# Eight residual slots for the first output projection, two of them loaded during the attention

## What was changed

Eight slots take the place of four. Tiles j % 8 = 0 and 1 use the third quarter's columns of rows 0 to 7 of `QP` (free when the third chunk's sums of squares have been taken), 2 to 5 the old slots, 6 and 7 the last quarter's columns (free one reduction after the first add). Tiles 0 and 1 are loaded inside the attention, right behind the third chunk's transposes, 2 to 5 after the last score as before, 6 and 7 behind the first store, the later ones in pairs, five and six tiles ahead. In the `QP` slots a partition holds a tile as four pieces of 256 f32. Semaphores for loads and stores now count pairs of tiles. The transposes of the last chunk are issued behind tile 4 and no longer tile 5, the last load of the quantiser behind tile 6, and its last turn behind tile 15 inside the loop.

```diff
--- before.py
+++ after.py
@@ -453,6 +453,9 @@
         for c in range(1, 4):
             if n == quants(unit_end(c, 8)):
                 sp_y0(k, s, c - 1)
+                if c == 3:
+                    sp_wo_load(k, 0)
+                    sp_wo_load(k, 1)
         sp_qload(k, q, n + 3)
         sp_qturn(k, q, n)
         if n:
@@ -947,10 +950,10 @@
 def dve_wo(k, s):
     for j in range(NT):
         k.ve.wait_ge(s.mm, j + 1)
-        k.ve.wait_ge(k.ld4[j % 4], 16 * (j // 4 + 1))
+        k.ve.wait_ge(k.ld4[j // 2 % 4], 32 * (j // 8 + 1))
         for oc in range(2):
-            x = k.XWO[:, j % 4, 512 * oc:512 * oc + 512]
-            add = k.ve.tensor_tensor(x, x, k.psA[:, 2 * (j % 2) + oc, :], op=ALU.add)
+            x = xwo(k, j)[:, 2 * oc:2 * oc + 2, :]
+            add = k.ve.tensor_tensor(x, x, k.psA[:, 2 * (j % 2) + oc, :].rearrange("p (a b) -> p a b", a=2), op=ALU.add)
         add.then_inc(s.add, 1)
         if j == 0:
             dve_ms0(k, k.s_att, 3, 3)
@@ -962,34 +965,52 @@
         k.qm += 1
 
 
-def sp_wo_load(k):
-    k.sy.wait_ge(k.s_att.sc, len(steps0()))
-    for j in range(4):
-        k.sy.dma_start(out=k.XWO[:, j, :], in_=k.xr[:, j, :]).then_inc(k.ld4[j], 16)
+def xwo(k, j):
+    s = j % 8
+    if s < 2:
+        return k.QPF[:, 4 * s:4 * s + 4, 512:768]
+    if s < 6:
+        return k.XWO[:, s - 2, :].rearrange("p (a b) -> p a b", a=4)
+    return k.QPF[:, 4 * s - 24:4 * s - 20, 768:1024]
+
+
+def sp_wo_load(k, j):
+    if j == 0:
+        k.sy.wait_ge(k.s_att.ms, 12)
+    elif j == 2:
+        k.sy.wait_ge(k.s_att.sc, len(steps0()))
+    elif j == 6:
+        k.sy.wait_ge(k.s_att.ms, 16)
+    elif j >= 8:
+        k.sy.wait_ge(k.st[j // 2 % 4], 32)
+    k.sy.dma_start(out=xwo(k, j), in_=k.xr[:, j, :].rearrange("p (a b) -> p a b", a=4)).then_inc(k.ld4[j // 2 % 4], 16)
 
 
 def sp_wo(k, s):
     sy = k.sy
+    for j in range(2, 6):
+        sp_wo_load(k, j)
     for j in range(NT):
         sy.wait_ge(s.add, j + 1)
-        sy.dma_start(out=k.x1r[:, j, :], in_=k.XWO[:, j % 4, :]).then_inc(k.st[j % 4], 16)
-        if 2 <= j < NT - 2:
-            sy.wait_ge(k.st[(j + 2) % 4], 16 * ((j + 2) // 4))
-            sy.dma_start(out=k.XWO[:, (j + 2) % 4, :], in_=k.xr[:, j + 2, :]).then_inc(k.ld4[(j + 2) % 4], 16)
-        if j == 5:
+        sy.dma_start(out=k.x1r[:, j, :].rearrange("p (a b) -> p a b", a=4), in_=xwo(k, j)).then_inc(k.st[j // 2 % 4], 16)
+        if j == 0:
+            sp_wo_load(k, 6)
+            sp_wo_load(k, 7)
+        if j >= 3 and j % 2 and j < 10:
+            sp_wo_load(k, j + 5)
+            sp_wo_load(k, j + 6)
+        if j == 4:
             sp_y0(k, k.s_att, 3)
         n = quants(NS0) + (j - 6) // 3
-        if j in (6, 9, 12):
-            if n + 3 < NQ:
-                sp_qload(k, k.q, n + 3)
+        if j == 6:
+            sp_qload(k, k.q, NQ - 1)
+        if j >= 6 and j % 3 == 0 and n < NQ:
             sp_qturn(k, k.q, n)
             sp_qstore(k, k.q, n - 1)
-    sp_qturn(k, k.q, NQ - 1)
-    sp_qstore(k, k.q, NQ - 2)
     sp_qstore(k, k.q, NQ - 1)
     sp_qend(k, k.q)
     for b in range(4):
-        sy.wait_ge(k.st[b], 16 * 4)
+        sy.wait_ge(k.st[b], 64)
 
 
 
@@ -2097,7 +2118,6 @@
     sp_proj(k, k.s_prj)
     k.meet(sy)
     sp_q(k, k.q, k.s_att)
-    sp_wo_load(k)
     sp_wo(k, k.s_wo)
     sp_ffn(k, k.s_ffn)
     k.meet(sy)
@@ -2184,6 +2204,7 @@
     k.R0, k.MS0, k.RST0 = ar.f32(2, 4), ar.f32(2, 4, 16), ar.f32(2, 4, 16)
     ar.off = 30720
     k.QP = ar.bf(16, T)
+    k.QPF = ar.th[:, 30720:30720 + 16 * T].bitcast(F32).rearrange("p (a b) -> p a b", a=16)
     XT0 = [ar.th[:, o:o + 2 * D].bitcast(F32) for o in
            [63488 + 2 * D * j for j in range(11)] + [8 * T + 2 * D * j for j in range(5)]]
     k.LNJ = ar.th[:, 26624:30720].bitcast(F32).rearrange("p (a b) -> p a b", a=2)
```

## The program it belongs to

```python
# x: (2048, 1024) f32 per core
xn = _layernorm(x)
# layer 0: attention with 16 heads, 4 key heads, causal, two softmaxes
y = rms_normed(softmax(q1 @ k1.T) @ v - lam * softmax(q2 @ k2.T) @ v)   # (2048, 1024)
x = x + y @ Wout.T + _L0_ffn_ref(xn, w_gate, w_up, w_down)   # fp4 quantised inputs and weights
# layer 1: linear attention and a two-deep local-attention network, added in the same way
```

## Baseline

| what | value |
|---|---|
| time, median of 3 | 3028.06 us (3025.18 to 3028.39) |
| time of the profiled execution | 3028.96 us |
| its span on the slowest core | 3027.4 us (cores: 3016.0 to 3027.4) |
| TensorE busy | 2620.3 us, 87% |
| VectorE busy | 1655.1 us, 55% |
| ScalarE busy | 1428.0 us, 47% |
| GpSimd busy | 355.0 us, 12% |
| output projection on TensorE | 841.5 to 936.0 us of the span |

### One profiled run, no edit

The page is one execution under the profiler, slowest core; times in us unless marked ns, Lnnn a source line. Parts: engine busy times, 40 slices in busy tenths (PEclk is TensorE's granted clock), DMA queues, the critical chain, the costliest instruction groups (busy, mean ns, idle before and its releaser), DMA issues.

```text
span 3027.4 us, 46618 instructions; the slowest of 8 cores (3016.0 to 3027.4 us)
## 1 busy us (share of the span) xinstructions
PE 2620.3 (87%) x17064; PEld 1287.2 (43%) x17064; DVE 1655.1 (55%) x1934; ACT 1428.0 (47%) x1822; POOL 355.0 (12%) x234
## 2 busy tenths in 40 slices
PE   3977777777769979988999878999999886999998
PEld 2434444444423434444544533444444442444444
DVE  7868998899966873785347262212216544221223
ACT  5689899999911212221358844101106865110110
POOL 0001223223231230221100000000000000000000
PEclk8988877888889999999999888999999898999999
DMA  7331348667688553444831114413443013431434
GB/s 191 59 80 44 78 112 171 151 141 172 146 222 240 152 117 101 122 73 78 151 54 20 24 21 70 73 28 53 69 70 57 12 19 55 76 55 22 77 89 158
DMA packets 325037, 280.21 MB, mean 93 GB/s; under 512 B 261584, under 2 KB 270032, under 8 KB 322256
## 3 DMA queue, kind: packets, MB, share of 16 engines
q1 hardware_dynamic: 289952, 180.74, 24.6%
q0 software_dynamic: 34864, 96.48, 17.2%
HBM read 252.39 MB, written 42.47 MB: 97 GB/s over the span
## 4 chain that ended last, share of the span: by engine, by line
PE 54%; ACT 13%; DVE 12%; DVEq 10%; issue 5%; DMA 3%; SPq 2%; ACTq 1%; POOL 0%; POOLq 0%
PE psA L1798 19%; PE psB L1819 10%; ACT ARENA L790 4%; PE psA L1561 3%; PE psA L1100 3%; ACT ARENA L1712 3%; DVEq L355 2%; DVEq L391 2%; PE psA L1765 2%; PE psA L1574 2%; PE psA L572 2%; DVEq L1233 1%; DVE QBUF L1228 1%; DVE QBUF L1234 1%; PE psB L1100 1%
## 5 line engine op out<-in xcount | busy, mean ns | idle before, releaser
L1798 PE MATMUL psA<-QBUF,ARENA 128*128 128x512 bf16 x2752 | 600.1, 381 | 20.6 <-DVE ARENA L1947 20.3
L790 ACT ACTIVATE ARENA<-psA 128x1024 bf16<-128x1024 f32 x544 | 530.8, 1037 | 46.4 <-PE psA L717 18.0
L1798 PEld LDWEIGHTS psA<-QBUF,ARENA 128*128 128x128 bf16 x2752 | 270.1, 98 | 350.7 <-issue 30.4
L1891 ACT ACTIVATE ARENA<-psA,B1GC 128x512 bf16<-128x512 f32 x168 | 115.2, 687 | 612.0 <-PE psA L1798 612.0
L1947 DVE SCALAR_TENSOR_TENSOR ARENA<-psA,B1AC,ARENA 128x512 bf16<-128x512 f32 (+1 forms) x176 | 131.9, 750 | 477.0 <-ACT ARENA L1891 468.3
L706 PE MATMUL psA<-ARENA 64*128 64x512 bf16 x896 | 204.0, 445 | 132.4 <-ACT ARENA L790 121.5
L1819 PE MATMUL psB<-ARENA 128*128 128x512 bf16 x1408 | 306.3, 379 | 0.0
L750 PE MATMUL psB<-ARENA 128*128 128x65 bf16 x4352 | 259.2, 209 | 14.0 <-DVE ARENA L817 13.3
L750 PEld LDWEIGHTS psB<-ARENA 128*128 128x128 bf16 x4352 | 202.0, 107 | 129.2 <-issue 123.9
L421 POOL TENSOR_TENSOR ARENA<-ARENA,QBUF 128x2048 bf16<-128x2048 bf16 (+1 forms) x42 | 151.4, 3606 | 593.2 <-DVE ARENA L392 593.2
L1819 PEld LDWEIGHTS psB<-ARENA 128*128 128x128 bf16 x1408 | 137.3, 98 | 163.6
(11 more groups left out here) (304 smaller groups left out, 3888.0 us busy)
## 6 DMA issues: line engine op xcount, KB each, us to landing
ARENA<-w POOLq DMA_DIRECT2D x84, 512.0 KB, 6.2
ARENA<-x_in SPq DMA_DIRECT2D x32, 512.0 KB, 8.9
x_s<-ARENA SPq DMA_DIRECT2D x32, 512.0 KB, 3.4
ARENA<-x_s SPq DMA_DIRECT2D x32, 512.0 KB, 4.9
QBUF<-wg SPq DMA_DIRECT2D x22, 512.0 KB, 5.5
QBUF<-wu SPq DMA_DIRECT2D x22, 512.0 KB, 5.1
ARENA<-wqgT_s POOLq DMA_DIRECT2D x10, 1024.0 KB, 6.6
ARENA<-wquT_s POOLq DMA_DIRECT2D x10, 1024.0 KB, 9.3
```

Of the source, the lines that this page charges most:

```text
L790: e.activation(k.U0[:, i % 4, :, :], k.psA[:, b:b + 2, :], AF.Exp).then_inc(s.ex, 1)
L1798: mm = t.matmul(k.psA[:, 2 * (st % 2) + ag, :], k.W1S[:, n % 4, ag, ic, :], k.XH[:, ic, c:c + 512], start=(ic == 0), stop=(ic == 7))
L1891: e.activation(k.GH[:, st % 2, :], k.psA[:, 2 * (st % 2) + 1, :], AF.Gelu, bias=k.B1GC[:, hc:hc + 1]).then_inc(s.ge, 1)
```

## Expected

The prediction took residual loads to bound the output projection. The opening's 10 us and 6 to 8 us from steadier later loads end the stage some 16 us earlier: 3012 us, range 3001 to 3024.

## On the chip

Change in run time: -0.37%.

The changed kernel takes 0.9963 of before (95% interval 0.9950 to 0.9976). On the 3028.06 us of before that is 3016.9 us, 11.2 us less (7.3 to 15.1). The forecast was 3012 us, 16 us less, with a range of 3001 to 3024.

What follows compares the result with a forecast made beforehand.

Steps and rivals of the forecast that it cites:

- the loads bound the stage: Output projection: residual loads bound it; VectorE waited 41.3 us for them and TensorE 29.0 us for VectorE's adds.
- its gain is carried: Behind the output projection: all of the wait is on the path, as the next stage is a TensorE stage.
- The ceiling of 45 us: Output projection: 102 us for 256 matmuls that would take 57 at the pace of the first 32; at most 45.
- The opening: Start of the output projection: tiles 0 and 1 are there with their products, the 11.65 us stall shrinks; 10 us gained.
- The steadier part: Later projection tiles: loads issued five tiles ahead hide their latency; 6 to 8 us more, as DMA engines are full.
- the two sources that the prediction named for this part: Later projection tiles: DMA gaps that close and a granted clock above 0.76 to 0.83, chiefly giving the 6 to 8 us.
- the full engines: From 880 to 945 us: DMA engines 90% to 105% busy, 17.7 MB in 65 us; eight slots remove no byte.
- The feared cost of 1 KB pieces: Projection loads and stores: DMA a fifth slower, some 13 us added, 3035 us; chance of slower by over 0.2%: 0.04.

## Looking back

### Why the prediction was right or wrong

**The main cause.** The change made the kernel 11.2 us faster (ratio 0.9963, 0.9950 to 0.9976) because residual tiles no longer came so late for VectorE's adds: its wait for them fell from 41.3 to 6.1 us on one core, and the projection went from 92.4 to 82.2 us on the median core. The gain has two halves there. TensorE stood about 5 us less, and its matmuls ran about 5 us faster (64.6 to 59.6 us busy), at a mean granted clock of 0.90 and no longer 0.84 on the core shown. That the steadier supply raised the clock is likely and not shown by a run of its own. With tiles 0 and 1 loaded behind the last score instead, and all else kept, the kernel took 0.9988 of before. So by the whole the loads during the attention are worth 7.6 us and the eight slots alone 3.6, give or take some 5; by the projection (86.7 us) they are worth 3 to 4.5 and 5.7. Which of the two is the larger is not settled.

**That the loads bound the stage and that its gain is carried: right.** The next stage's first matmul that needs the last add starts 12.3 us earlier on that core, the projection is 10.2 us shorter on the median core, and the whole is 11.2 us shorter. No loss in a later stage shows.

**The ceiling of 45 us: read too high.** The prediction took the 102 us from 841.5 to 943.45 as the projection's. The timeline of before shows matmuls of the next stage in them:

```profile
936.03 1.89 PE L1147 MATMUL psB<-ARENA 128*128 128x512 bf16 x8
937.76 1.89 PE L1150 MATMUL psB<-ARENA 128*128 128x512 bf16 x8
939.49 1.89 PE L1147 MATMUL psB<-ARENA 128*128 128x512 bf16 x8
941.21 1.89 PE L1150 MATMUL psB<-ARENA 128*128 128x512 bf16 x8
```

These 32 matmuls are work that has to be done anyway. The projection itself took some 95 us on that core, against 57 at the opening pace, so some 38 us could be had: 29 of them waits for VectorE, and 9 matmuls at a lower clock.

**The opening, 10 us forecast: right where it was read, but not kept.** The add of tile 0 comes 11.1 us earlier than before and that of tile 3 9.1 us. Of this lead only 3 to 4.5 us are left at the end of the projection: with tiles 0 and 1 loaded behind the last score it took 86.7 us, against 82.2 and 83.8 in two profiles of the changed kernel.

**The steadier part, 6 to 8 us forecast on top of the opening's ten: this step failed.** The prediction let loads issued five tiles ahead close DMA gaps and raise the clock, and added the result to the opening. At the add of tile 8 the lead was indeed 21.0 us. Then 11.6 us of it went in one place, and at the end the steadier part had left 0 to 3 us on top of the ten (10.2 us in the projection of the median core, 12.3 on the core shown). Between tiles 8 and 9 VectorE stood 16.8 us for the last load of the fp4 quantiser (14 to 17 us on every core), where it had stood 0.9 us before, and TensorE 17.2 us behind it. The prediction followed the waits that the change removes and not the other loads in the same queue. SyncE issues this load behind the store of tile 6. On the way there it was held for 10.35 us by the issues of three stores, stood 6.3 us until the stores of tiles 0 and 1 had landed and so freed the slots of tiles 8 and 9, a wait that the change itself brought, and spent 9.31 us on the issues of four transposes. What each of these cost was not tried alone; with no loads during the attention the wait for the stores was at most 2.2 us on any core, and VectorE still stood 11 to 14 us for this load. So the load moved forward only 7.8 us (898.66 to 890.85), while its reader moved forward by 21.0, and from issue to use it took 10.7 us instead of 7.9.

Of the two sources that the prediction named for this part, the DMA gap closed from 860 to 880 us (share 0.63 to 0.96), but behind it, from 880 to 945 us, the engines were full before and after (0.97 and 1.04). The granted clock from 880 to 920 us did not rise (0.83 and 0.76 before, 0.78 and 0.79 after); it rose ahead of that, from 0.85 to 1.00 in the 20 us from 860 on.

**The wait shown by an experiment, as far as it goes.** With the quantiser's last load issued three tiles earlier the wait vanished on every core and the projection fell from 82.2 to 75.6 us; measured again it was 77.7 against 83.8, and only 80.3 against 83.6 on the median of cores 4 to 7. Waits for residual tiles rose from 4 to 9 us to 17 to 23 in exchange. With the load early and each residual load cut to a quarter (6.3 MB fewer, the same order of issues) it fell to 65.6 us, and the whole kernel to 0.9913. So two things kept the gain from its ceiling: the place of one load in the queue, some 3 to 7 us of the projection, and the bytes of the residual loads, about 10 us, whether through full DMA engines or through the issues that they hold up. The prediction had named the full engines and not the place of the load. What the first is worth in the whole kernel stays open: two measurements gave 0.9968 (0.9945 to 0.9992) and 0.9951 (0.9931 to 0.9971), on either side of the 0.9962 of the changed kernel.

**The feared cost of 1 KB pieces: not there.** The prediction's strongest way to a slower kernel had such pieces slow the DMA engines by a fifth, a figure that no row showed. With all 16 tiles in such pieces, 6144 packets more, the projection took 83.7 us against 82.2 and 83.8 in two profiles of the changed kernel, and the whole 0.9971 (0.9959 to 0.9982). The Trainium skill, in "DMA: Bandwidth & Descriptors", section Specifications, puts the smallest transfer for line rate at 512 B. These pieces lie above it, and the measurement agrees.

### What to carry to other kernels

When prefetch makes an in-order engine faster, list everything else that this engine waits for in the stretch, with the place of each load in the issuing queue: a wait of 0.9 us before became one of 16.8 us, since its load moved forward by 7.8 us and its reader by some 20. A load that has to wait for its slot to be stored holds everything behind it in an in-order queue; here SyncE stood 6.3 us at such a place. More slots move loads ahead but take no byte away. Where the DMA share is already 0.9 to 1.05, count the bytes that leave the stretch, and expect waits that are removed at one place to come back in part at another. And look at how long the matmuls run as well as at the waits: here half of what the projection gained lay in their pace.

### What the runs showed of the hardware that was not expected

Issuing can itself become a wait. One store of 512 KB took SyncE at most 1.5 us to issue before, and up to 5.8 us after the change on the same core, with SyncE held for 10.35 us by three of them from 860.09 on. With the residual loads cut to a quarter the longest was 1.2 us, though the order was the same, and with the eight slots but no loads during the attention it was at most 1.6 us on any core. In the changed kernel, just then, two 1 MB weight loads that GpSimd had issued at 860.10 and 860.70 were under way too. The Trainium skill, in "DMA: Bandwidth & Descriptors", section "Issuing engines are not separate DMA queues", says that DMAs run on the same 16 engines and interleave whichever engine started them. The trace agrees as far as it shows the crowding: the share was 0.96 at 320 GB/s from 860 to 880 us. How much of the held issue is due to those loads was not tried.

The low clock of the long stall fell where it cost little. The granted clock of TensorE was 1.00 from 860 to 880 us and 0.78 and 0.79 in the next two windows of 20 us, which hold the 17 us hole, a mean between the levels of 1.2 and 2.4 GHz. Yet the 80 matmuls behind the hole took 18.6 us (905.70 to 924.26), where the opening pace gives 17.7. With the quantiser's load early the same two windows had 0.91 and 0.83, but TensorE was busy for 62.2 us in the projection and not 59.6: several shorter waits went with slower matmuls than one long wait did. With the residual loads cut as well the windows had 0.91 and 1.00, and TensorE was busy for 57.6 us.
